# The experts' second weight as one 256-column product of its high and low part

**Profiler page.** How to read it: one execution, slowest core, us unless ns; L and a number is a source line. 1 busy time by engine, 2 the same in 40 slices (tenths; PEclk the granted TensorE clock), 3 DMA queues, 4 the chain that set the end, 5 groups by cost and what they waited for, 6 DMA issues and landing times. The chain is left out here.

```text
span 1027.9 us, 16533 instructions
## 1 busy us (share of the span) xinstructions
PE 933.6 (91%) x5284; PEld 540.1 (53%) x5285; DVE 632.0 (61%) x1045; ACT 507.9 (49%) x854; POOL 674.9 (66%) x425
## 2 busy tenths in 40 slices
PE   4999999999999999899989999999999998923996
PEld 3655545555555545555555555555555555312885
DVE  5675547665667746774867476765667466433664
ACT  3545536554465537544654466543654465241442
POOL 3666667768486858675867768684867586634665
PEclk9999999999999999999999999999999999965998
DMA  3411101101000100010001100010101000153331
GB/s 72 106 32 22 23 22 22 22 22 42 21 21 21 42 21 22 12 31 20 21 21 29 35 21 21 21 42 21 21 21 43 1 23 22 42 174 101 100 104 37
DMA packets 68960, 39.08 MB, mean 38 GB/s; under 512 B 40241, under 2 KB 57781, under 8 KB 68928
## 3 DMA queue, kind: packets, MB, share of 16 engines
q1 hardware_dynamic: 61984, 31.31, 12.9%
q0 software_dynamic: 2816, 6.32, 1.8%
q10 hardware_dynamic: 4128, 1.05, 0.6%
HBM read 29.45 MB, written 9.19 MB: 38 GB/s over the span
## 5 line engine op out<-in xcount | busy, mean ns | idle before, releaser
L1067 POOL TENSOR_TENSOR prob_sums<-prob_sums,probs 128x1024 f32<-128x1024 f32 x127 | 301.4, 2373 | 12.0
L1063 POOL TENSOR_TENSOR prob_sums<-probs 128x1024 f32<-128x1024 f32 x64 | 152.4, 2381 | 238.5 <-ACT probs L820 226.3
L820 ACT ACTIVATE probs<-logits 128x1024 f32<-128x1024 f32 x256 | 262.5, 1026 | 89.5 <-PE logits L603 66.8
L931 DVE TENSOR_REDUCE negmax<-logits 128x2 fp32r<-128x1024 f32 x193 | 231.4, 1213 | 54.5 <-PE logits L586 52.8
L614 PE MATMUL W<-probs,V 128*64 128x512 f32 x1024 | 233.8, 598 | 0.7 <-ACT out_T L825 0.7
L614 PEld LDWEIGHTS W<-probs,V 128*64 128x64 f32 x1024 | 67.9, 136 | 126.5 <-issue 119.6
L936 DVE COPY V<-W 128x512 f32<-128x512 f32 x55 | 37.8, 688 | 150.9 <-PE W L578 150.9
L597 PE MATMUL logits<-q_hi,k_hi 64*128 64x512 f32 x512 | 111.3, 430 | 13.6 <-DVE rowT_lo L284 13.4
L825 ACT ACTIVATE out_T<-W 128x512 f32<-128x512 f32 x64 | 38.3, 598 | 167.2 <-PE W L614 167.2
L603 PE MATMUL logits<-shift,one_row 64*128 64x512 f32 x512 | 102.9, 397 | 3.8 <-DMA shift<-negmax 3.8
L597 PE MATMUL logits<-q_hi,k_lo 64*128 64x512 f32 x512 | 102.8, 397 | 0.0
(11 more groups left out here) (223 smaller groups left out, 1458.2 us busy)
## 6 DMA issues: line engine op xcount, KB each, us to landing
rden_rows<-rden_rows_dram SPq DMA_DIRECT2D x62, 256.0 KB, 4.0
rest<-sorted_rows_dram SPq DMA_DIRECT2D x40, 64.5 KB, 1.9
xb<-sorted_rows_dram SPq DMA_DIRECT2D x40, 64.0 KB, 1.9
sorted_rows_dram<-filling SPq DMA_DIRECT2D x16, 128.5 KB, 4.2
x_all<-in_x SPq DMA_DIRECT2D x8, 256.0 KB, 4.0
shift<-negmax SPq DMA_DIRECT2D x128, 2.0 KB, 2.0
up_raw<-in_up_w SPq DMA_DIRECT2D x1, 2048.0 KB, 9.7
den<-den_rows SPq DMA_DIRECT2D x124, 2.0 KB
```

Source lines behind the costliest of these rows:

```text
L820: nc.scalar.activation(probs[:, p % 2, :, u, :], logits_area(u)[:, :, :], ACT.Exp, scale=0.125).then_inc(s["exp_done"], 1)
L931: nc.vector.tensor_reduce(negmax[:, p % 2, :, j], maxima_area(j, head)[:, :, :], AX.X, ALU.max, negate=True).then_inc(s["max_done"], 1)
L1063: nc.gpsimd.tensor_tensor(total, probs[:, p % 2, :, 0, :], probs[:, p % 2, :, 1, :], ALU.add).then_inc(s["sums_step"], 1)
L1067: nc.gpsimd.tensor_tensor(total, total, probs[:, p % 2, :, u, :], ALU.add).then_inc(s["sums_step"], 1)
```

**Old kernel.**

| what | value |
|---|---|
| time, median of 3 runs | 1028.17 us (1026.53 to 1028.74) |
| the profiled execution's own time | 1029.71 us |
| its span, from the first to the last instruction | 1027.9 us |
| mean granted TensorE clock, share of full speed | 0.971 |
| busy share of the span: TensorE, VectorE, GpSimd, ScalarE | 91%, 61%, 66%, 49% |
| first and last product with the second weight start at | 947.8 us, 1020.2 us |
| granted TensorE clock, 930 to 949 us / 949 to 960 us / 960 to 1021 us | 0.50 / 0.93 / 1.00 |

**Task.**

```python
def _L0_ffn_ref(x, scale, centroids, up_w, down_w):      # up_w 8x128x512, down_w 8x256x128
    skip = x
    xn = _rms_norm(x, scale)
    ids = jnp.argmin(_dist2(xn, centroids), axis=-1)
    out = jnp.zeros_like(x)
    for e in range(N_EXPERTS):
        h = jnp.einsum('bsd,dh->bsh', xn, up_w[e])
        a, g = jnp.split(h, 2, axis=-1)
        y = jnp.einsum('bsh,hd->bsd', a * jax.nn.silu(g), down_w[e])
        out = jnp.where((ids == e)[..., None], y, out)
    return out + skip
x = L0_attn_query
x = x + _L0_attn_ref(_layernorm(x, axis=-1), ...)
x = x + _L0_ffn_ref(_layernorm(x, axis=-1), ...)
```

**Modification.** The high and the low part of the second weight are kept side by side, 128 columns of high and 128 of low for each half of the hidden width. One 256-column product with the high part of the hidden rows writes high x high into columns 0 to 127 of the result and high x low into columns 128 to 255; low x high is added to columns 0 to 127 by a 128-column product as before. VectorE adds the two halves of the result to the residual rows in two additions; the second waits for the first. The two operations that split the weight, once in the kernel, write in pieces of 128 columns.

```diff
@@ -1147,8 +1147,9 @@
         up_hi = sb("up_hi", [P, NE * sh.F2], F32R)
         up_lo = sb("up_lo", [P, NE * sh.F2], F32R)
         down_raw = sb("down_raw", [P, NE * CH * P])
-        down_hi = sb("down_hi", [P, NE * CH * P], F32R)
-        down_lo = sb("down_lo", [P, NE * CH * P], F32R)
+        down = sb("down", [P, NE * CH, 2, P], F32R)
+        down_hi, down_lo = down[:, :, 0, :], down[:, :, 1, :]
+        down_rows = down[:, :, :, :].rearrange("f c s d -> f (c s d)")
         block_no_int = sb("block_no_int", [P, bl.COUNT], I32)
         block_no = sb("block_no", [P, bl.COUNT])
         filling = sb("filling", [P, bl.WIDTH])
@@ -1190,7 +1191,7 @@
         names = """up_in down_in up_hi_done down_hi_done weights_split held block_no_done fill_done empty_out
             pool_setup tables_step tables_ready fill_out
             xbT_done xbT_hi_done xbT_lo_done up_done gate_done act_done actT_done act_hi_done act_lo_done down_done
-            result_ready""".split()
+            half_ready result_ready""".split()
         s = {n: sem("f_" + n) for n in names}
         s_xb = [sem(f"f_xb{i}") for i in range(RUN)]
         s_rest = [sem(f"f_rest{i}") for i in range(RUN)]
@@ -1310,11 +1311,14 @@
                 pe.wait_ge(s["act_lo_done"], j + 1 + CR["act_lo_done"])
                 pe.wait_ge(s["result_ready"], j - 1 + CR["result_ready"])
                 for c in range(CH):
-                    rows_c, w = slice(c * P, (c + 1) * P), bass.ds(first + c * P, P)
-                    pe.matmul(yb[u % 2][:, 0:P], act_hi[:, u % 2, rows_c], down_hi[:, w], start=(c == 0), stop=False)
-                    pe.matmul(yb[u % 2][:, 0:P], act_hi[:, u % 2, rows_c], down_lo[:, w], start=False, stop=False)
-                    mm = pe.matmul(yb[u % 2][:, 0:P], act_lo[:, u % 2, rows_c], down_hi[:, w], start=False,
-                                   stop=(c == CH - 1))
+                    rows_c, both = slice(c * P, (c + 1) * P), 2 * c * P
+                    for part in ("hi", "lo") if c == 0 else ("lo", "hi"):
+                        if part == "hi":
+                            mm = pe.matmul(yb[u % 2][:, 0:2 * P], act_hi[:, u % 2, rows_c],
+                                           down_rows[:, bass.ds(first + both, 2 * P)], start=(c == 0), stop=(c == CH - 1))
+                        else:
+                            pe.matmul(yb[u % 2][:, 0:P], act_lo[:, u % 2, rows_c],
+                                      down_rows[:, bass.ds(first + both, P)], start=False, stop=False)
                 mm.then_inc(s["down_done"], 1)
 
             at = [pe.alloc_register(f"weights_at{i}") for i in range(2 * RUN)]
@@ -1324,7 +1328,7 @@
                 pe.load(at, weights_at[0:1, bass.ds(r, 1), :].rearrange("p o n -> p (o n)"))
 
             def place(i):
-                most = (NE - 1) * (CH * P if i < RUN else sh.F2)
+                most = (NE - 1) * (2 * CH * P if i < RUN else sh.F2)
                 return pe.snap(at[i], min_val=0, max_val=most)
 
             def run(r, first=False, last=False):
@@ -1365,7 +1369,7 @@
             act.wait_ge(s["up_in"], 16)
             nc.scalar.activation(up_hi[:, :], up_raw[:, :], ACT.Copy).then_inc(s["up_hi_done"], 1)
             act.wait_ge(s["down_in"], 16)
-            nc.scalar.activation(down_hi[:, :], down_raw[:, :], ACT.Copy).then_inc(s["down_hi_done"], 1)
+            nc.scalar.activation(down_hi, down_raw[:, :].rearrange("f (c d) -> f c d", d=P), ACT.Copy).then_inc(s["down_hi_done"], 1)
 
             act.sem_inc(s["act_hi_done"], 1)
 
@@ -1448,7 +1452,7 @@
                                           across(ends[3][:, PAD:PAD + NE], bl.COUNT), ALU.is_ge))
             table(nc.vector.tensor_reduce(expert_f[:, :], past[:, :, :], AX.X, ALU.add))
             table(nc.vector.tensor_scalar(expert[:, BEHIND:BEHIND + bl.COUNT], expert_f[:, :], float(NE - 1), None, ALU.min))
-            for part, (back, size) in enumerate(((0, CH * P), (BEHIND, sh.F2))):
+            for part, (back, size) in enumerate(((0, 2 * CH * P), (BEHIND, sh.F2))):
                 runs = RUNS + 1 - part
                 nc.vector.tensor_scalar(weights_at[:, 0:runs, part * RUN:(part + 1) * RUN],
                                         expert[:, back:back + runs * RUN].rearrange("p (r u) -> p r u", u=RUN),
@@ -1485,6 +1489,9 @@
                 dve.wait_ge(s_rest[u], 16 * (r + q) + 16)
                 dve.wait_ge(s["down_done"], RUN * (r + q) + u + 1 + CR["down_done"])
                 nc.vector.tensor_tensor(rest[:, u, 0:D], rest[:, u, 0:D], yb[u % 2][:, 0:D], ALU.add
+                                        ).then_inc(s["half_ready"], 1)
+                dve.wait_ge(s["half_ready"], RUN * (r + q) + u + 1)
+                nc.vector.tensor_tensor(rest[:, u, 0:D], rest[:, u, 0:D], yb[u % 2][:, D:2 * D], ALU.add
                                         ).then_inc(s["result_ready"], 1)
 
             def run(r, first=False, last=False):
@@ -1520,7 +1527,7 @@
             routing.residual(pool, last, TILES * last)
             routing.send(pool, last)
             pool.wait_ge(s["down_hi_done"], 1)
-            nc.gpsimd.tensor_tensor(down_lo[:, :], down_raw[:, :], down_hi[:, :].bitcast(F32), ALU.subtract
+            nc.gpsimd.tensor_tensor(down_lo, down_raw[:, :].rearrange("f (c d) -> f c d", d=P), down_hi.bitcast(F32), ALU.subtract
                                     ).then_inc(s["weights_split"], 1)
 
 
```

**Forecast.** The prediction took TensorE to pace the experts' stage away from the run ends. It summed 40 x 0.20 us, or 8 us, less about 0.5 us for VectorE, to 1020.7 us, range 1018.3 to 1024.5.

**Outcome.** The kernel now needs 0.56% less time.

| what | before | after |
|---|---|---|
| time, median of 15 runs each | 1028.17 us (1024.49 to 1032.98) | 1023.25 us (1017.65 to 1026.14) |
| ratio after / before | | 0.9944, 95% interval 0.9928 to 0.9960 |
| the profiled execution: own time, span | 1029.71 us, 1027.9 us | 1017.65 us, 1015.9 us |
| one block to the next, within a run of eight | 1.70 us | 1.49 us |
| run end: last up product of a run to the first of the next, four in all | 11.44 us | 11.31 us |

A block's up product is its first product with the first weight; the distance of two of their starts is one block to the next. The kernel became faster by 0.56%, 5.8 us by the ratio, with 4.1 to 7.4 us as its interval. The two profiled executions lie 12 us apart: that of after was the fastest of its fifteen, and that of before lay 1.5 us above its median.

What follows compares the result with a forecast made beforehand.

Steps and rivals of the forecast that it cites:

- The main cause: Experts' stage, second-weight products: four instead of six on TensorE, which sets the pace; a block loses 0.18 to 0.22 us.
- The price of a 256-column product: TensorE, second-weight products: 0.11 to 0.13 us each, from half the 512-column pitch, 0.12 us; four products take 0.44 to 0.48 us.
- the other case: TensorE: cost linear between the two pitches, 0.15 us per 256-column product, four take 0.52 us; 5.6 us saved over 40 blocks.
- The loss to VectorE: Experts' stage: VectorE, nearly level with TensorE at 1.49 us, may hold back a few hundredths per block; about 0.5 us.
- the count of blocks: Experts' stage: the saving of 0.20 us per block is taken for all 40 blocks, 8 us.
- The four run ends: Ends of the eight-block runs: their pauses stay, while the saving of 0.20 us is multiplied by all 40 blocks.
- scatters: Output's scatter: stays as it was, no gain or loss counted.
- the second addition take back at the very end: Very end of the kernel: VectorE's second addition takes back what the last products gain; no separate size given.

**Why the prediction was right, and where its sum was off.**

The prediction was 1020.7 us, with 1018.3 to 1024.5 us as its range; the measured median is 1023.25 us.

**The main cause held.** The kernel is faster because TensorE, which paces the experts' stage, makes four products per block with the second weight instead of six. A block went from 1.70 to 1.49 us. With the two wide products taken apart into narrow ones, six products again, and the layout and both additions kept, the block was 1.70 us and the time the same as before (ratio 1.0007, 0.9985 to 1.0028). The prediction had 0.18 to 0.22 us saved per block; 0.21 us was measured between most blocks, and 0.20 us on average over the steps within a run.

**The price of a 256-column product held, and its reason was not in the prediction.** The prediction took it at 0.11 to 0.13 us, as half of what a 512-column product takes (0.24 us), and named a cost rising linearly from the 128-column to the 512-column product, 0.15 us, as the other case. Halving alone does not explain the rows: it would give a 128-column product 0.06 us, and six of those start 0.11 us apart. Weight loads start 0.11 to 0.12 us apart in the changed kernel, whether the product has 128 or 256 columns. With the wide products cut to 128 columns (and one addition in both kernels) the block fell only from 1.49 to 1.47 us: 0.01 us per product. So a narrow product pays mostly for its weight load, and the further 128 columns pass behind it. That the halved figure came out right was in part luck: 0.12 us, half of 0.24 us, happens to lie next to the 0.11 us of a load. The Trainium skill, "TensorE: Matmul & The Clock Gate", section "LDWEIGHTS (loading the stationary operand)", gives a load's time in ns as its columns over 1.2, which is 107 ns for 128 columns as an estimate; the 0.11 us of the trace agree. The Trainium skill's table in the same page's section "Back-to-back issue gap", which is for products by themselves, gives 262 cycles for 256 columns, 109 ns at 2.4 GHz as an estimate, about as long as that load, which the 0.01 us fits.

**The loss to VectorE did not come.** The prediction took 0.5 us off the gain because two additions might hold back a block by a few hundredths of a us. Without the second addition the block stayed at 1.49 us and VectorE waited 0.34 us for the gate again; with a third one VectorE needed 1.70 us for a block, of which that addition's step is 0.32 us. VectorE thus needs 1.38 us with two additions, so the second one fits, with about 0.1 us to spare.

**The step that was mis-sized is the count of blocks.** The prediction multiplied 0.20 us by all 40 blocks, 8 us. In the two traces the 30 steps within a run, from the sixth block's up product (its first product with the first weight) to the last block's, gave 5.94 us, 0.198 each. The four run ends gave 0.13 us in all where 0.8 us had been counted: from the last up product of a run to the first of the next it was 11.44 us in sum before and 11.31 us after. Waits ahead of the first weight load of a run, the kernel before and then the changed one:

```profile
974.25 0.19 PEld L1293 LDWEIGHTS hidden<-up_hi,xbT_hi 128*128 128x128 f32 x1 [1.28 <-issue]
```

```profile
966.31 0.19 PEld L1294 LDWEIGHTS hidden<-up_hi,xbT_hi 128*128 128x128 f32 x1 [1.53 <-issue]
```

TensorE reached the end of the run sooner and stood longer there: the four waits add up to 4.53 us before and 5.48 us after. Its sequencer loads the places of the next run's weights at that point, 1.1 to 1.2 us at each of the four turns. The row of the changed kernel has all six such loads of the stage, with least, median and longest time in ns:

```profile
L1328 PEldq TENSOR_LOAD <-weights_at x6: 1112/1193/1294, 936.6 to 1004.5; - x6
```

At all four turns of both traces the first weight load of the run starts 0.2 to 0.4 us after the load of the places has ended. That this load, and not another part of the loop's turn, holds the end of the pause was not tried, and why the pause grew stays open. At the end of the span, last up product to the last instruction, the time grew by 0.19 us (12.24 to 12.43 us), and the first two of the stage's 39 steps have no second-weight products at all. With the three early blocks that do have them, about 0.6 us at 0.2 us each, the traces account for 0.6 + 5.94 + 0.13 - 0.19 = 6.5 us, inside the measured 4.1 to 7.4 us; the prediction had 7.5 us. The 0.5 us taken off for VectorE, which were not lost there, made up for a third of what the count of blocks had too much (8 against 6.5 us): that is luck.

The end of the span is GpSimd's, whose scatters (the indirect DMA of each block's rows to the output) the prediction took to stay as they were. The last ones of the changed kernel, with the last addition:

```profile
1008.21 0.99 POOL L1542 DMA_INDIRECT out_x<-rest  x1 [0.16 <-POOL hold L1541]
1008.36 0.29 DVE L1494 TENSOR_TENSOR rest<-rest,y 128x128 f32<-128x128 f32 x1
1009.22 0.21 POOL L1541 TENSOR_TENSOR hold<-power 128x1 f32<-128x1 f32 x1
1009.59 0.99 POOL L1542 DMA_INDIRECT out_x<-rest  x1 [0.16 <-issue]
```

The last six steps from one scatter to the next are 1.38 to 1.39 us here, and GpSimd waits for no addition in them; before, four of the last six were 1.50 to 1.74 us, with a wait for the addition. The last scatter starts 0.94 us after the last addition has ended (0.72 us before), and from its start to the end of the span it is 6.31 us in both. The prediction had the second addition take back at the very end what the last products gain. Without that addition the 12.43 us were 12.14 us.

**What the profiles show beyond that cannot be credited to the change.** Over the first five steps from block to block the changed kernel's trace is another 2.3 us shorter than the 0.6 us, since the clock came back from half 3 to 4 us after the first up product and not about 9 us after it. It rose ahead of the first product that the change touches. The late return was seen in both traces with six products and the early one in all four with four, so a link with the change is not ruled out. With six products, the new layout and both additions the return was late, so the layout alone does not bring the early one. The traces differ earlier still: the first up product came 35.2 us after the clock had fallen to half in the two late ones and 33.7 to 34.4 us after it in the four early ones. Why, and whether it would be so in further executions, stays open. With these 2.3 us the traces would ask for 8.8 us, more than the interval holds.

**What to carry to other kernels.**

Where narrow products start one weight load apart, look for pairs that share the weights held in the array: laid side by side, they make one product that costs hardly more, and the two halves can be added on an engine with room. Work out the room of that engine from the steps between its starts and not from the sum of durations. Multiply a saving per block only by the blocks whose pace that engine sets: the four run ends of this kernel gave back 0.13 us of the 0.8 us counted for them. Look for the next limit as well: after this change TensorE takes 1.49 us per block, VectorE needs 1.38 us and GpSimd's scatters come no closer than 1.38 us, so a further saving on TensorE can be worth only about 0.1 us per block, as an estimate.

**What was not expected of the hardware.**

VectorE's second addition, which waits for the first one's result, started 0.31 to 0.32 us after the first one's start, while an addition that waits for nothing of VectorE started 0.19 to 0.20 us after the start of a 0.28 us operation. Waiting for its own engine thus cost about 0.12 us, and the sum of durations (1.68 us for five operations) overstates the cycle of 1.38 us by a fifth.
